# A mixture-of-experts kernel with its indirect DMAs paced: one scatter in flight, and at most two pairs of gathers ahead of the sums

### What is the reference?

```python
h = layernorm(x) * (1 + ca) + sa
x = x + ga * attention(h)                    # gated linear recurrence, d_head 64
h = layernorm(x) * (1 + cb) + sb
logits = h @ Wr + br                         # 8 experts
topk_w, topk_idx = top_k(logits, 2);  topk_w = softmax(topk_w)
gate = sum(one_hot(topk_idx) * topk_w)
y = relu(h @ W1 + b1) @ W2 + b2              # per expert, 128 -> 256 -> 128
x = x + gb * einsum('te,eth->th', gate, y)
```

### Which lines change?

Every scatter that isn't the first of its batch now waits on GpSimd until the scatter before it has landed. The first gather of a pair waits until the sum of the pair two before it has been made. All tables of ticks are new. The arithmetic is the same.

```diff
     TICK = dict(
-        load=(492, 522, 553, 585, 615, 650, 682, 715, 744, 781, 816, 848, 892, 928),
+        load=(575, 606, 636, 668, 701, 736, 769, 803, 850, 884, 914, 945, 977, 1026),
-        out=(951, 1011, 1013, 1024, 1093, 1138, 1140, 1149),
+        out=(829, 1069, 1105, 1107, 1176, 1219, 1221, 1231),
-        scat=(340, 345, 350, 355, 360, 365, 370, 375, 381, 386, 412, 417, 422, 427, 432, 437, 444, 449, 454, 459, 464, 469,
-            474, 479, 595, 600, 605, 610, 625, 630, 635, 640, 675, 680, 685, 690, 695, 700, 705, 710),
-        gat=(835, 840, 845, 850, 855, 860, 865, 870, 875, 880, 885, 890, 895, 900, 905, 910, 915, 920, 925, 934, 939, 944,
-            949, 954, 1040, 1045, 1050, 1055, 1060, 1065, 1070, 1075, 1080, 1085, 1090, 1095, 1100, 1105, 1110, 1115),
+        scat=(299, 311, 323, 335, 347, 359, 371, 383, 388, 400, 413, 425, 437, 449, 461, 473, 478, 490, 502, 514, 526, 539,
+            551, 563, 633, 648, 660, 673, 695, 710, 723, 735, 740, 752, 764, 778, 791, 806, 823, 836),
+        gat=(903, 908, 913, 918, 934, 939, 944, 949, 954, 959, 964, 969, 974, 990, 1019, 1024, 1034, 1039, 1044, 1049, 1054,
+            1059, 1076, 1081, 1121, 1126, 1131, 1136, 1141, 1146, 1153, 1158, 1163, 1168, 1173, 1178, 1183, 1188, 1196, 1201),
...
@@ gpsimd, scat @@
                         if b == GROUPS[GROUP_OF[b]][0]:
                             pool.wait_ge(s_spare[GROUP_OF[b]], 16 * (E + 1))
+                    if n % NSC > 0:
+
+                        pool.wait_ge(s_scat[m % 2], 16 * (NSC * (m // 2) + n % NSC))
                     g_.indirect_dma_start(out=h_slots[GROUP_OF[b]], out_offset=bass.IndirectOffsetOnAxis(slot[:, b, i, j:j + 1], 0),
                                           in_=h2k[m % 2][:, j, :], in_offset=None).then_inc(s_scat[m % 2], 16)
@@ gpsimd, gat @@
                         if m >= 2:
                             pool.wait_ge(s_o, m - 1)
+                    if i == 0 and n >= 4:
+
+                        pool.wait_ge(s_mix, n // 2 - 1)
                     g_.indirect_dma_start(out=yg[m % 2][:, j, i, :], out_offset=None, in_=y_slots[GROUP_OF[b]],
                                           in_offset=bass.IndirectOffsetOnAxis(y_slot[:, b, i, j:j + 1], 0)).then_inc(s_gat[m % 2][j], 16)
```

More of the change, by code:

```diff
@@ L98, in adaln_mlstm_moe_kernel @@
     TICK = dict(
-        load=(492, 522, 553, 585, 615, 650, 682, 715, 744, 781, 816, 848, 892, 928),
-        store=(583, 646, 648, 680, 713, 775, 812, 814, 846, 923, 926, 981, 1009, 1022),
-        out=(951, 1011, 1013, 1024, 1093, 1138, 1140, 1149),
[L102 to L105, removed]
-        scat=(340, 345, 350, 355, 360, 365, 370, 375, 381, 386, 412, 417, 422, 427, 432, 437, 444, 449, 454, 459, 464, 469,
-            474, 479, 595, 600, 605, 610, 625, 630, 635, 640, 675, 680, 685, 690, 695, 700, 705, 710),
@@ L108, in adaln_mlstm_moe_kernel @@
-        gat=(835, 840, 845, 850, 855, 860, 865, 870, 875, 880, 885, 890, 895, 900, 905, 910, 915, 920, 925, 934, 939, 944,
-            949, 954, 1040, 1045, 1050, 1055, 1060, 1065, 1070, 1075, 1080, 1085, 1090, 1095, 1100, 1105, 1110, 1115),
[L110 to L157, removed]
+        load=(575, 606, 636, 668, 701, 736, 769, 803, 850, 884, 914, 945, 977, 1026),
+        store=(666, 699, 766, 799, 801, 827, 880, 882, 975, 1008, 1024, 1067, 1085, 1103),
+        out=(829, 1069, 1105, 1107, 1176, 1219, 1221, 1231),
@@ new lines, in adaln_mlstm_moe_kernel @@
+        n0p=(37, 63, 273),
+        rest=(41,),
+        rms=(78, 149, 227, 328, 430, 574, 667, 787),
+        rs1=(168, 249, 340, 420, 533, 691, 783, 986),
+        scat=(299, 311, 323, 335, 347, 359, 371, 383, 388, 400, 413, 425, 437, 449, 461, 473, 478, 490, 502, 514, 526, 539,
+            551, 563, 633, 648, 660, 673, 695, 710, 723, 735, 740, 752, 764, 778, 791, 806, 823, 836),
+        gat=(903, 908, 913, 918, 934, 939, 944, 949, 954, 959, 964, 969, 974, 990, 1019, 1024, 1034, 1039, 1044, 1049, 1054,
+            1059, 1076, 1081, 1121, 1126, 1131, 1136, 1141, 1146, 1153, 1158, 1163, 1168, 1173, 1178, 1183, 1188, 1196, 1201),
@@ new lines, in adaln_mlstm_moe_kernel @@
+        hid=(627, 636, 659, 665, 689, 700, 728, 734, 771, 777, 795, 801, 821, 827, 851, 857, 910, 916, 937, 943, 968, 974,
+            1019, 1025, 1053, 1060, 1086, 1092),
+        dh=(249, 257, 301, 355, 380, 483, 526, 550, 861, 888, 896, 952, 961, 990, 1013, 1039, 1095, 1107, 1122, 1136, 1150,
+            1164, 1178, 1193),
+        gTe=(214, 868, 1082),
+        acc0=(222, 885, 1114),
+        n0a=(45, 77, 149, 162, 288, 294, 488, 682),
+        hT=(57, 104, 196, 279, 386, 494, 591, 740),
@@ new lines, in adaln_mlstm_moe_kernel @@
+        sq=(59, 117, 199, 282, 389, 514, 633, 759),
+        q=(68, 146, 225, 306, 404, 518, 674, 762),
+        hga=(71, 155, 239, 324, 435, 532, 680, 765),
+        th=(88, 160, 241, 361, 440, 586, 695, 807),
+        E=(107, 111, 114, 120, 184, 188, 191, 194, 267, 271, 274, 277, 363, 367, 370, 373, 471, 475, 478, 481, 613, 617, 621,
+            624, 709, 714, 717, 720, 833, 837, 840, 843),
+        hhc=(143, 230, 316, 402, 511, 671, 756, 950),
+        h2T=(181, 264, 352, 432, 556, 706, 813, 1036),
@@ new lines, in adaln_mlstm_moe_kernel @@
+        e2=(202, 287, 377, 467, 713, 816, 850, 1059),
+        h2k=(284, 375, 464, 588, 725),
+        gain_d=(105, 140, 217, 227),
+        hb=(618, 649, 678, 712, 763, 786, 811, 836, 897, 926, 954, 994, 1038, 1072),
+        n0s=(45, 50, 55, 62, 68, 258, 266),
+        n0m=(44, 76, 287),
+        k=(73, 145, 222, 311, 398, 558, 659, 775),
+        mse=(77, 148, 226, 314, 429, 573, 666, 781),
+        vz=(82, 154, 232, 334, 435, 581, 672, 794),
+        a=(91, 164, 241, 342, 443, 598, 690, 804),
@@ new lines, in adaln_mlstm_moe_kernel @@
+        scan=(97, 168, 249, 349, 447, 602, 700, 814),
+        far=(102, 178, 263, 354, 467, 610, 705, 826),
+        Pw=(115, 118, 120, 122, 188, 192, 195, 197, 273, 277, 279, 281, 369, 372, 377, 379, 477, 480, 482, 484, 621, 623,
+            626, 628, 715, 724, 729, 731, 838, 841, 844, 846),
+        den=(134, 211, 300, 392, 499, 643, 743, 911),
+        x1=(151, 239, 324, 409, 523, 681, 768, 975),
+        st1=(161, 242, 327, 413, 526, 684, 771, 978),
+        ag1=(165, 246, 331, 417, 530, 688, 778, 982),
@@ new lines, in adaln_mlstm_moe_kernel @@
+        xn1=(173, 253, 344, 424, 537, 695, 805, 990),
+        lgd=(191, 276, 362, 457, 572, 717, 831, 1049),
+        mx=(198, 282, 364, 459, 599, 719, 847, 1054),
+        ix=(200, 284, 366, 461, 607, 721, 849, 1057),
+        oh=(203, 288, 374, 465, 613, 726, 853, 1060),
+        g0=(205, 658, 819, 822, 829, 832, 854, 1062),
+        gates=(207, 856, 1066),
+        da=(307, 357, 401, 452, 533, 546, 562, 587, 892, 906, 968, 997, 1013, 1028, 1077, 1103, 1118, 1132, 1147, 1161, 1176,
+            1190, 1204, 1219),
@@ L158, in adaln_mlstm_moe_kernel @@
+        pick=(295, 383, 471, 629, 735),
+        list=(485, 750),
+        places=(551, 863),
+        comb=(933, 935, 952, 961, 972, 1018, 1032, 1043, 1051, 1075, 1085, 1093, 1138, 1151, 1158, 1170, 1181, 1194, 1208,
+            1213),
+        yb=(655, 692, 732, 765, 791, 823, 860, 872, 930, 958, 1020, 1063, 1082, 1100),
         fill=(),
         more_fill=(),
[L160 to L190, removed]
+        gain_p=(110, 188),
@@ new lines, in adaln_mlstm_moe_kernel @@
+        T=(615, 645, 673, 709, 759, 784, 809, 833, 878, 923, 951, 988, 1035, 1070),
+        up=(622, 626, 654, 657, 684, 695, 718, 727, 766, 770, 790, 794, 816, 819, 842, 846, 905, 909, 932, 936, 963, 967,
+            1012, 1016, 1048, 1052, 1081, 1084),
+        dn=(646, 650, 669, 688, 714, 724, 742, 747, 780, 786, 803, 812, 835, 838, 866, 869, 919, 925, 947, 953, 990, 994,
+            1037, 1041, 1071, 1075, 1094, 1097),
+        du=(244, 252, 294, 330, 361, 446, 522, 545, 857, 871, 891, 912, 956, 974, 998, 1028, 1063, 1103, 1117, 1131, 1145,
+            1159, 1174, 1188),
@@ new lines, in adaln_mlstm_moe_kernel @@
+        dd=(272, 323, 372, 408, 470, 538, 554, 571, 884, 898, 940, 981, 1005, 1019, 1056, 1086, 1110, 1124, 1138, 1152, 1166,
+            1181, 1195, 1209),
+        gT=(211, 864, 1079),
+        b2p=(218, 880, 1099),
+        xT=(52, 99, 162, 259, 370, 442, 588, 692),
+        qk=(60, 134, 208, 301, 391, 510, 629, 755),
+        ms=(72, 142, 221, 309, 418, 564, 661, 776),
+        V=(67, 138, 213, 304, 416, 561, 642, 773),
+        V3=(75, 150, 229, 312, 431, 578, 665, 785),
+        S13=(77, 151, 230, 315, 432, 581, 679, 797),
@@ new lines, in adaln_mlstm_moe_kernel @@
+        F=(88, 160, 237, 339, 440, 586, 682, 801),
+        S0=(102, 174, 265, 354, 458, 608, 705, 828),
+        abc=(92, 165, 243, 343, 444, 599, 693, 807),
+        S2=(95, 167, 263, 351, 456, 601, 702, 827),
+        pv=(123, 198, 282, 381, 485, 633, 733, 848),
+        hgaT=(132, 226, 307, 394, 495, 666, 751, 929),
+        hhT=(140, 227, 313, 398, 506, 667, 753, 930),
+        proj=(147, 234, 319, 405, 516, 675, 760, 970),
```

(5 more changed lines are left out.)

### What does the profiler show before the change?

One profiled execution on the slowest core, in us unless ns is written; L12 is line 12 of the kernel. 1 busy time (PEld: TensorE's weight loads), 2 busy tenths in 40 slices (PEclk: granted clock), 3 DMA queues, 4 the chain that ended last, 5 costly groups with the idle time before them and its releaser, 6 DMA issues.

```text
span 335.3 us, 5644 instructions
## 1 busy us (share of the span) xinstructions
PE 277.7 (83%) x1761; PEld 227.6 (68%) x1761; DVE 193.2 (58%) x767; ACT 135.1 (40%) x321; POOL 111.1 (33%) x173
## 2 busy tenths in 40 slices
PE   2499889999959797899699399998449999994692
PEld 2376658778838676689599289886437878763462
DVE  3657678788637494867378157622225866522246
ACT  1356253642634650753274146453023452530230
POOL 8170201105745473104253510007733340277000
PEclk9999979999989997999799979999857999997698
DMA  3999999920110111556575454667431661511103
GB/s 102 260 283 284 285 283 284 288 60 2 40 33 16 39 41 56 210 208 218 186 251 199 140 186 154 214 232 262 147 116 55 229 204 32 158 52 50 47 2 94
DMA packets 63795, 50.32 MB, mean 150 GB/s; under 512 B 4819, under 2 KB 55414, under 8 KB 63766
## 3 DMA queue, kind: packets, MB, share of 16 engines
q1 hardware_dynamic: 60978, 44.59, 42.6%
q0 software_dynamic: 2624, 5.31, 5.5%
q10 hardware_dynamic: 164, 0.07, 0.1%
HBM read 11.50 MB, written 20.71 MB: 96 GB/s over the span
## 4 chain that ended last, share of the span: by engine, by line
PE 65%; another core or an unknown queue 12%; DVE 7%; issue 7%; ACT 2%; DMA 2%; POOL 2%; SPq 2%; DVEq 0%; ACTq 0%; POOLq 0%
PE bank L1218 12%; PE bank L1209 12%; PE bank L1183 7%; PE bank L1194 7%; PE bank L1143 5%; PE bank L1292 3%; PE bank L1317 3%; DMA x_all<-in_L_attn_x_dram 2%; PE bank L1245 2%; PE bank L1330 2%; PE bank L1249 2%; PE bank L1255 1%; PE bank L1172 1%; PE bank L1135 1%
## 5 line engine op out<-in xcount | busy, mean ns | idle before, releaser
L1218 PEld LDWEIGHTS bank<-w_all,hid_d 128*128 128x128 f32 x384 | 50.2, 208 | 17.9 <-issue 16.2
L1218 PE MATMUL bank<-w_all,hid_d 128*128 128x128 f32 x384 | 52.3, 293 | 10.0 <-issue 8.4
L661 POOL DMA_INDIRECT yg<-y_slots,y_slot x40 | 38.5, 963 | 62.5 <-DMA y_slots<-yb 42.9
L1050 DVE SCALAR_TENSOR_TENSOR acc<-bank,gates,acc 128x128 f32<-128x128 f32 x96 | 26.9, 344 | 49.2 <-remote 26.8
L1209 PE MATMUL bank<-h2d,w_all 128*128 128x512 f32 x96 | 48.9, 632 | 2.6 <-ACT hid_d L701 2.6
L647 POOL DMA_INDIRECT h_slots<-h2k,slot x40 | 39.5, 988 | 26.5 <-DVE slot L1076 15.6
L701 ACT ACTIVATE hid_d<-bank,w_all 128x512 f32<-128x512 f32 x48 | 31.9, 687 | 40.8 <-PE bank L1209 21.5
L690 ACT ACTIVATE hid<-bank,wl 128x128 f32<-128x128 f32 x108 | 30.0, 375 | 25.0 <-PE bank L1183 20.8
L1194 PE MATMUL bank<-wl,hid 128*128 128x128 f32 x216 | 30.1, 282 | 8.4 <-issue 8.4
L1194 PEld LDWEIGHTS bank<-wl,hid 128*128 128x128 f32 x216 | 27.5, 198 | 9.7 <-issue 9.7
L635 POOL TENSOR_TENSOR rms<-ms_eps,minus_half 128x4 f32<-128x4 f32 x8 | 8.2, 1028 | 69.4 <-DVE ms_eps L933 69.2
(11 more groups left out here) (201 smaller groups left out, 458.7 us busy)
## 6 DMA issues: line engine op xcount, KB each, us to landing
wl<-w_all SPq DMA_DIRECT2D x54, 321.0 KB
h_slots<-zeros SPq DMA_DIRECT2D x8, 832.0 KB, 8.7
h_slots<-zeros SPq DMA_DIRECT2D x8, 576.0 KB, 7.3
xl<-h_slots SPq DMA_DIRECT2D x54, 64.0 KB
y_slots<-yb SPq DMA_DIRECT2D x12, 256.0 KB
x_all<-in_L_attn_x_dram SPq DMA_DIRECT2D x8, 256.0 KB, 5.9
out_dram<-x_all SPq DMA_DIRECT2D x8, 256.0 KB, 2.7
w_all<-in_L_ffn_W_dram SPq DMA_DIRECT2D x1, 1024.0 KB, 7.7
```

The source lines that it names most:

```text
L661: g_.indirect_dma_start(out=yg[m % 2][:, j, i, :], out_offset=None, in_=y_slots[GROUP_OF[b]], in_offset=bass.IndirectOffsetOnAxis(y_slot[: ...
L1050: last = v.scalar_tensor_tensor(acc[:, j, :], dense_banks(b)[2][:, j * D:(j + 1) * D], gates[n // E % 2][:, j, e:e + 1], acc[:, j, :], ALU ...
L1218: last = t_.matmul(dense_banks(b)[2][:, j * D:(j + 1) * D], hid_d[n % 2][:, u, j * P:(j + 1) * P], w_all[:, e, at:at + D], start=u == 0, s ...
```

### What were the times without the change?

| | |
|---|---|
| median of 3 runs (lowest, highest) | 339.2 us (334.33, 339.56) |
| profiled execution, its own time | 337.06 us |
| its span | 335.3 us |
| busy: TensorE, VectorE, ScalarE, GpSimd | 277.7, 193.2, 135.1, 111.1 us |
| share of the chain that ended last: TensorE | 65% |
| the same: "another core or an unknown queue" | 12% |
| the same: "issue" | 7% |
| software DMA queue (the scatters and gathers) | 2624 packets, 5.31 MB, 5.5% of the 16 engines' span |
| indirect DMA issue on GpSimd, mean: gather, scatter | 963, 988 ns |

### What was expected?

TensorE was taken to bound the kernel, halted where GpSimd issues indirect DMAs in a row. The new table's 305 us without halts, about 18 us of remaining halts and one us outside the span gave 324 us, range 308 to 345.

### Faster or slower?

The kernel now needs 4.6% less time.

The changed kernel takes 318.3 us (median of 4 runs, 316.26 to 320.47) against 338.1 us for the kernel before (334.33 to 339.56): a ratio of 0.954, 95% interval 0.946 to 0.962. The profiled execution has a span of 318.7 us.

What follows compares the result with a forecast made beforehand.

Steps and rivals of the forecast that it cites:

- the halts that nothing named releases: TensorE stands still where GpSimd issues indirect DMAs in a row; such steps are 12% of the span, some 40 us.
- perhaps their instructions: In the scatter and gather stretches, a pile of indirect DMAs holds back something all engines need, possibly their instructions.
- both waits help: Across scatter and gather stretches, the change as a whole thins the pile of indirect DMAs and should remove most halts.
- the scatters' own delay: On GpSimd, a scatter cost 1.3 us and now costs issue plus landing, delaying each group's loads.
- The price of a scatter: On GpSimd, issue plus landing near 3 us: a plain 32 KB load took 3.2, the new table spaces scatters 12 ticks.
- The other side that the prediction feared: Second group's sixteen scatters: landing 5 us, not 3; loads slip 32 us, time about 345 us; slower by over 2%: 0.20.
- The sum by ticks: Whole kernel at 0.248 us a tick: old table ends at 285 us without halts, new one at 305 us.
- 20 us of added serial work: Whole kernel: the new table's 1231 ticks against the old 1149, ending at 305 us instead of 285 without halts.
- 32 us of halts removed: Whole kernel: of 50 us of halts and slips, a little over a third, about 18 us, stays; the rest goes.

### Why was the prediction right, and which of its steps missed?

**The main cause.** The change gained because it broke up the long runs of gathers, indirect DMAs that GpSimd issues one behind the other. With the new order of stages and no wait the kernel took 334.4 us; with the wait that holds gathers back until sums are made, and nothing else added, 314.3 us. While 11 to 16 gathers follow each other at 1.25 us, TensorE crawls: in the kernel before neighbouring products start 1.4 to 2.2 us apart where eight take 0.89 us, and ScalarE and VectorE wait 4 to 19 us for products that the records show as long ended. Putting 3.0 us of arithmetic that nothing reads on GpSimd after every fourth gather, with no wait at all, gave 318.2 us, so the harm comes from many gathers issued close together. Whether their number or their rate counts isn't separated by this: pauses change both. The scatters bear on it, as 24 of them, mostly 2.5 us apart and each waiting for the one before to land, left no such wait over 3 us.

**The forecast.** 324 us was predicted with 308 to 345 as the range; 318.3 us came. Its reading of the profile was right in this: the halts that nothing named releases belong to runs of indirect DMAs, with the new tables they are worth more than what serial scatters add, and thinning the runs makes the kernel faster.

**The mechanism behind the halts was half right.** The prediction took it that the pile of indirect DMAs holds back something all engines need, "perhaps their instructions". TensorE isn't the only one held back: in the kernel before, beside its crawl, SyncE took 7.9 us to issue four weight loads that otherwise take it 2.6 us. But not all are: GpSimd issued its gathers every 1.25 us throughout, VectorE ran five short instructions from 235.4 to 236.6 us at their usual pace, and the long waits of ScalarE and VectorE are for TensorE's products. And it isn't instructions: TensorE stops at each of six neighbouring instructions of one group, and the list of DMA queues from 239 to 249 us of the kernel before has no instruction packet at all. The Trainium skill (Runtime: NRT & Kernel Launch, "Instruction fetch mechanics") describes instructions as coming in blocks of 16 KiB, 256 of them. By that, late blocks would give one stop in 256 instructions, not six in a row; in the trace one queue of instruction packets agrees with that size (14 packets, 0.23 MB) and another has about half of it (15 packets, 0.12 MB). The queues from 239 to 249 us:

```profile
q1 hardware_dynamic: 576, 1.32, 33.6%
q0 software_dynamic: 225, 0.46, 18.5%
```

**That both waits help missed.** The prediction let the scatter's wait and the gather's wait remove halts together. The scatter's wait removes halts too (in the changed kernel ScalarE and VectorE have no "remote" wait over 3 us from 74 to 200 us, without it two, of 6.0 and 3.0 us; one of 6.0 us that ends at 204.6 us, beside the last scatters, has no named release either), but it makes the first gather later, by 4.4 us. Taking it out of the change brings 318.3 down to 314.3 us. With the old tables it costs 22 us (345.7 us with both waits, 323.7 with the gather's alone). Its trace shows one reason: small computations for the layer norms stand behind the waiting scatters on GpSimd, and VectorE waits 38.7 us for them. The prediction had only the scatters' own delay as a cost, and no term for what stands behind them.

**The price of a scatter was about right.** Issue plus landing was put near 3 us, from a plain load's 3.2 us. From one scatter to the next it took mostly 2.5 us in the first group and 3.4 us on average in the second, where weight loads share the DMA engines. The other side that the prediction feared, 5 us a landing, didn't come, except for two gaps of 5.1 and 5.5 us.

**The sum by ticks came out by luck.** It set 20 us of added serial work against 32 us of halts removed, and both terms were too large. Measured by taking things out, with the new tables: the new order is worth 3.7 us (338.1 to 334.4; 2.8 us against the 337.2 that the kernel before took beside it), which isn't clear of the noise; the gather's wait is worth 20.1 us (334.4 to 314.3, and 20.3 us with the scatter's wait in place, 338.6 to 318.3); the scatter's wait costs 4 us. So the added work is 4 us and not 20, and what is removed is 20 us and not 32. Ticks tell the order on each engine; that the new table ends 82 ticks later shows in no time.

**Where the gain lies.** From the last group's first gather to the end it took 44.1 us before and 32.6 after, 11.5 of the 16.6 us by which the span shrank. There sixteen gathers had followed each other, and ScalarE had waited 11.4 us in one piece. What is left of the trouble there follows the longest run that the gather's wait lets through, eight gathers from 295.1 to 305.1 us: VectorE waits 3.8 us for a product up to 306.6 us, its next sum comes late, and the next gather is held back for that sum. The chain at the end runs through it (start us, us, what):

```profile
305.08 2.91 issue
...
309.48 2.56 DMA yg<-y_slots,y_slot
```

The last sum follows at 312.1 us, and TensorE's last product is recorded to end at 313.2 us, so both paths reach the end nearly together.

**What stays open.** Why a run of gathers or scatters slows TensorE and SyncE isn't settled: what the two share, and whether the DMA packets or GpSimd's making of them is in the way. Arithmetic on GpSimd is excluded, by the kernel with pauses; nothing tried here separates the other two, nor the number of gathers in a run from their rate. Scatters in short runs with pauses weren't tried.

### What carries over to other kernels?

When several engines wait at once and the trace names no release, look at which engine makes what they wait for, and at what GpSimd issues meanwhile: three runs of 11 to 16 gathers cost the kernel with the new tables 20 us. Break such runs, and not by waiting for each landing: runs of four with a 3 us gap were enough, while waiting for every scatter delayed what stood behind it on GpSimd and cost 4 to 22 us. Where a stage begins is found by counting its instructions, as the named releaser can be the wrong one: the pair of gathers at 275.0 us of the changed kernel was held for a sum and is shown as released by a store. Take two waits that arrive together apart before keeping both.

### What did the runs show of the hardware?

- A run of indirect DMAs of 128 rows of 512 B, issued 1.25 us apart, slows TensorE from about 0.11 us (0.89 / 8) to 1.4 to 2.2 us for a 128x128x128 product pass. It recovered 2 to 3 us after the last issue: at 249.4 us after a last issue that ended at 246.3, and at 235.0 us after one that ended at 233.0.
- It slows SyncE's issue of plain DMAs too: four weight loads took 7.9, 5.6 and 8.1 us to issue among or just behind 13 to 16 gathers (the kernel before, new tables with no wait, and with the scatter's wait alone). The usual time is 2.6 us, and the longest elsewhere 4.0 us.
- Eight gathers in a row already show it a little: 3.8 us of wait behind them in the changed kernel. Runs of four left no wait over 3.5 us.
- During it the records of TensorE understate the time: products recorded as ended at 222.81 us were read at 234.98 us.
- The DMA engines needn't be full for it: from 290 to 320 us of the kernel before they were busy 18% at 50 GB/s, while TensorE lost 8.3 us. From 225 to 250 us they were busy 55%.
- The crawl costs twice, since TensorE's clock falls behind it: in the kernel with new tables and no wait the granted clock was 0.89 of full speed (2.4 GHz) on average between the groups' first gathers, and 1.00 with the gather's wait. In the kernel before it was 0.50 from 242 to 254 us, also over the last 4 of these, when TensorE was fully busy again.
